# Two latent buffers, loads on ScalarE's queue, and a new order of the output products

**Trace summary.** The page is one execution under the profiler, slowest core; times in us unless marked ns, Lnnn a source line. Parts: engine busy times, 40 slices in busy tenths (PEclk is TensorE's granted clock), DMA queues, the critical chain, the costliest instruction groups (busy, mean ns, idle before and its releaser), DMA issues.

```text
span 769.2 us, 12510 instructions
## 1 busy us (share of the span) xinstructions
PE 732.6 (95%) x4260; PEld 598.6 (78%) x4260; DVE 473.8 (62%) x840; ACT 364.6 (47%) x696; POOL 281.2 (37%) x250
## 2 busy tenths in 40 slices
PE   8779999899999999999889999999999999999997
PEld 8766767676776866766568888888788888888886
DVE  5788868787786867866746353534565664536233
ACT  3548566666657657465754233332233333333221
POOL 7676767576675766564732000000001000000000
PEclk9999999999999999999999999999999999999999
DMA  9143424224142232414201300000000000000000
GB/s 303 27 118 83 110 54 119 45 67 119 37 125 54 59 105 50 109 46 115 55 15 49 138 1 1 0 0 1 1 1 0 1 1 0 28 1 27 1 28 28
DMA packets 51785, 40.79 MB, mean 53 GB/s; under 512 B 32401, under 2 KB 40209, under 8 KB 51601
## 3 DMA queue, kind: packets, MB, share of 16 engines
q1 hardware_dynamic: 51584, 39.75, 19.1%
q10 hardware_dynamic: 144, 0.33, 0.1%
HBM read 26.16 MB, written 2.23 MB: 37 GB/s over the span
## 4 chain that ended last, share of the span: by engine, by line
PE 87%; DVE 7%; issue 4%; POOL 1%; ACT 0%; DVEq 0%; SPq 0%; ACTq 0%; POOLq 0%
PE ps L83 20%; PE ps L84 20%; PE ps L85 19%; PE ps L439 8%; PE ps L422 7%; PE ps L396 3%; PE ps L295 3%; DVE Qt L926 2%; PE ps L384 1%; DVE negmax L907 1%; PE ps L383 1%; PE ps L301 1%; PE ps L589 1%; DVE QT_lo L813 1%; PE ps L330 1%
## 5 line engine op out<-in xcount | busy, mean ns | idle before, releaser
L1057 DVE SCALAR_TENSOR_TENSOR htmp<-ps,silu 128x512 f32<-128x512 f32 x64 | 44.3, 692 | 141.0 <-PE ps L85 131.5
L907 DVE TENSOR_REDUCE negmax<-ps 128x4 fp32r<-128x1024 f32 x64 | 78.2, 1222 | 62.8 <-PE ps L396 62.0
L1257 POOL TENSOR_TENSOR mrstd<-mvare,half 128x4 f32<-128x4 f32 x12 | 16.4, 1367 | 265.7 <-DVE mvare L1034 265.7
L626 ACT ACTIVATE H_hi<-htmp 128x512 fp32r<-128x512 f32 x80 | 50.6, 632 | 128.2 <-DVE htmp L1057 128.2
L774 ACT ACTIVATE silu<-ps 128x512 f32<-128x512 f32 x80 | 47.8, 598 | 106.4 <-PE ps L85 106.4
L1170 POOL TENSOR_TENSOR Qt<-Qt,turned 128x512 f32<-128x512 f32 x64 | 83.3, 1301 | 30.5 <-issue 19.9
L1218 POOL TENSOR_TENSOR rows_s<-rows_s,sprod 128x768 f32<-128x768 f32 x40 | 75.3, 1882 | 44.2 <-ACT sprod L626 44.2
L675 ACT ACTIVATE E<-ps 128x512 f32<-128x512 f32 x128 | 72.4, 591 | 20.7 <-PE ps L85 15.7
L926 DVE TENSOR_TENSOR Qt<-ps,cs_s 64x1024 f32<-64x1024 f32 x63 | 77.4, 1228 | 2.9 <-PE ps L384 1.0
L84 PE MATMUL ps<-Wd_lo,H_hi 128*128 128x256 f32 x256 | 72.4, 283 | 0.0
L85 PE MATMUL ps<-Wd_hi,H_lo 128*128 128x256 f32 x256 | 72.4, 283 | 0.0
(11 more groups left out here) (164 smaller groups left out, 1863.9 us busy)
## 6 DMA issues: line engine op xcount, KB each, us to landing
rB<-rdram SPq DMA_DIRECT2D x64, 128.0 KB, 3.0
turned<-Qt SPq DMA_DIRECT2D x126, 64.0 KB, 2.0
basis_s<-in_basis SPq DMA_DIRECT2D x8, 768.0 KB, 4.3
Wn<-rows_s SPq DMA_DIRECT2D x8, 384.0 KB, 5.7
X<-in_x SPq DMA_DIRECT2D x8, 256.0 KB, 3.2
QT_hi<-negmax SPq DMA_DIRECT2D x128, 1.0 KB, 2.0
wo_s<-in_wo SPq DMA_DIRECT2D x4, 512.0 KB, 4.0
out_x<-X SPq DMA_DIRECT2D x4, 512.0 KB, 2.9
```

Of the source, the lines that this page charges most:

```text
L626: return act.activation(dst, src, ACT.Copy, **kw)
L907: dve.tensor_reduce(negmax[:, n % 2, :, :], ps[:, 0:2, :].rearrange("p i (j k) -> p i j k", k=SEQ), AX.X, ALU.max, negate=True).then_inc(m ...
```

**Timings so far.**

| what | value |
|---|---|
| time, median of 3 runs | 774.65 us (772.13 to 776.79) |
| time of the profiled execution | 771.42 us |
| span of the profiled execution | 769.2 us |
| TensorE busy | 732.6 us (95%) |
| VectorE busy | 473.8 us (62%) |
| ScalarE busy | 364.6 us (47%) |
| GpSimd busy | 281.2 us (37%) |
| TensorE busy in 20 to 40 us, 40 to 60 us | 15.58 us, 16.55 us |
| TensorE busy in 240 to 280 us, 360 to 400 us | 37.35 us, 34.59 us |
| TensorE busy in 480 to 600 us | 120.00 us |
| rows_s to Wn, DMA from issue to landing | 5.7 us median, 8 times |

**Reference program.**

```python
x = hidden_states                                    # (8, 256, 256) float32
# attention on n = layernorm(x); 16 heads, 128 plain + 64 rotary columns
q_latent = layernorm(n @ q_a_w.T, w, b)              # 192 wide
q_nope   = q_latent @ q_b_w.T
q_rope   = rope(q_latent @ q_rope_w.T)
kv_latent, k_rope = split(n @ kv_a_w.T)              # 64 + 64
kv_latent = layernorm(kv_latent, w, b)
k_nope, v = split(kv_latent @ kv_b_w.T)
probs = softmax(concat(q_nope, q_rope) @ concat(k_nope, rope(k_rope)).T * scale)
x = x + (probs @ v) @ o_w.T
# feed-forward: weights by Catmull-Rom interpolation of 2033 control points
gate_w, up_w, down_w = (spline(cp) for cp in (gate_cp, up_cp, down_cp))
x = x + (silu(n @ gate_w.T) * (n @ up_w.T)) @ down_w.T
# convolution block
x = x + ((n @ W_in_x.T @ conv_w.T) * D * silu(n @ W_in_z.T)) @ W_out.T
# feed-forward block again
```

**Change tried.** The latent tiles ql1 and ql2 get a second buffer, picked by the parity of the batch, and the copy into them waits for the query products of the batch before the last. The loads of the spline basis, of the inputs of later batches and of the output weights, and the store of the spline rows, are issued on ScalarE's queue instead of SyncE's, the row store in the first step of the next batch. In even steps the output product stands in front of the values. In the last four steps the key scores stand behind both. The low part of the queries (q_rest) is made for step n+2 at the end of VectorE's step n, after the rotation, instead of for step n+1 at its start. In step 3 the turns of the next latents stand at the end, and the first output weights are joined a step later. At the start, three pieces of weight work are reordered.

```diff
--- before.py
+++ after.py
@@ -130,8 +130,8 @@
         cosT = one(attn, "cosT", [P, TT, ROPE])
         sinT = one(attn, "sinT", [P, TT, ROPE])
         xaT = pair(attn, "xaT", [P, KT, SEQ])
-        ql1 = pair(attn, "ql1", [P, SEQ])
-        ql2 = one(attn, "ql2", [P, SEQ], F32R)
+        ql1 = pair(attn, "ql1", [P, 2, SEQ])
+        ql2 = one(attn, "ql2", [P, 2, SEQ], F32R)
         zq = one(attn, "zq", [P, TT, QL])
         xn = one(attn, "xn", [P, TT, HID])
         kr = one(attn, "kr", [P, TT, 2, ROPE])
@@ -369,6 +369,8 @@
             def query(t, dq, bank=Q):
 
                 idx = dq % PAIRS
+                par = (t.b + dq // PAIRS) % 2
+                z_hi, z_lo, z2 = ql1[0][:, par, :], ql1[1][:, par, :], ql2[:, par, :]
                 if idx == 0:
                     t.need(pe, f_lo, 5, 5 * (dq // 8) + (5 if dq else 4))
                 if t.b == 0 and dq in (0, 4):
@@ -379,9 +381,9 @@
                     t.need(pe, qnope_done, 8, dq)
                 for j in range(2):
                     h, cols = 2 * idx + j, bank[:, j * SEQ:(j + 1) * SEQ]
-                    f32r_matmul3(pe, cols, Wq1[0][:, h, :], Wq1[1][:, h, :], ql1[0][:], ql1[1][:], True, False)
-                    pe.matmul(cols, lhsT=Wq2s[:, h, :], rhs=ql2[:], start=False, stop=False, skip_group_check=True)
-                    last = pe.matmul(cols, lhsT=Wq2l[:, h, :], rhs=ql2[:], start=False, stop=True, skip_group_check=True)
+                    f32r_matmul3(pe, cols, Wq1[0][:, h, :], Wq1[1][:, h, :], z_hi, z_lo, True, False)
+                    pe.matmul(cols, lhsT=Wq2s[:, h, :], rhs=z2, start=False, stop=False, skip_group_check=True)
+                    last = pe.matmul(cols, lhsT=Wq2l[:, h, :], rhs=z2, start=False, stop=True, skip_group_check=True)
                 last.then_inc(q_full, 1)
 
             def row_scores(n, i):
@@ -466,9 +468,6 @@
                     turn_k(t, 1)
                 if s == 3 and 1 <= b < NB - 1:
                     turn_q(t, 1)
-                if n == 3:
-                    turn_k(t, 1)
-                    turn_q(t, 1, U)
                 if n + 1 < LAST:
                     row_scores(n + 1, 0)
                     row_scores(n + 1, 1)
@@ -477,21 +476,26 @@
                     key_scores(n, 1)
                 if n + LEAD < LAST:
                     query(t, s + LEAD)
-                if 0 < n < LAST and n % 2 == 0:
+                if 0 < n < LAST - 4 and n % 2 == 0:
                     key_scores(n, 0)
                     key_scores(n, 1)
+                if n == PAIRS // 2 + 2:
+                    join_output(3)
+                if n % 2 == 0 and 0 <= (n - 6) // 2:
+                    output((n - 6) // 2)
                 if n % 2 == 0 and 0 <= n // 2 - 1 < GROUPS:
                     values(n // 2 - 1)
-                if n % 2 == 0 and 0 <= (n - 6) // 2:
-                    output((n - 6) // 2)
-                if 0 < n < LAST and n % 2 == 1:
+                if 0 < n < LAST and (n % 2 == 1 or n >= LAST - 4):
                     key_scores(n, 0)
                     key_scores(n, 1)
+                if n == 3:
+                    turn_k(t, 1)
+                    turn_q(t, 1, U)
                 if n == 1:
                     latents(t, 1, 0)
                     latents(t, 1, 1, O)
-                if 2 <= n <= PAIRS // 2 + 1:
-                    join_output(n - 2)
+                if 3 <= n <= PAIRS // 2 + 1:
+                    join_output(n - 3)
                 if s == 4 and b + 2 < NB:
                     turn_x(t, 2)
                 if s == 5 and b + 2 < NB:
@@ -643,10 +647,10 @@
 
             def split_q(t, dj, bank=F, sooner=0):
                 t.need(act, f_full, 5, 5 * dj + 5 - sooner)
-                if dj:
-                    t.need(act, q_full, 8, 8)
-                copy(ql1[0][:], bank[:, 0:SEQ])
-                copy(ql2[0:QK2, :], bank[0:QK2, SEQ:2 * SEQ]).then_inc(f_hi, 1)
+                t.need(act, q_full, 8, 8 * (dj - 1))
+                par = (t.b + dj) % 2
+                copy(ql1[0][:, par, :], bank[:, 0:SEQ])
+                copy(ql2[0:QK2, par, :], bank[0:QK2, SEQ:2 * SEQ]).then_inc(f_hi, 1)
 
             def query_weights_rope(g):
 
@@ -693,6 +697,31 @@
                 for w in range(3):
                     last = copy((rows_s if m == 0 else sprod)[:, w, :], basis_s[:, m, :], scale=ctrl_s[:, w, m:m + 1])
                 last.then_inc(tap_mul, 1)
+
+            def load_taps(b):
+
+                if b > 0:
+                    act.wait_ge(tap_mul, b * TAPS)
+                act.dma_start(basis_s[:].rearrange("p m c -> p (m c)"), basis[b]).then_inc(basis_loaded, 16)
+                act.dma_start(ctrl_s[:], ctrl[b]).then_inc(basis_loaded, 16)
+
+            def rows(b):
+
+                if b == 0:
+                    act.wait_ge(bo_kept, PAIRS // 2)
+                act.wait_ge(tap_add, (b + 1) * (TAPS - 1))
+                act.dma_start(Wn[:, :, b, :], rows_s[:]).then_inc(rows_kept, 16)
+
+            def next_x(b):
+
+                tiles = slice(b * TT, (b + 1) * TT)
+                act.dma_start(X[:, :].rearrange("p (t d) -> p t d", d=HID)[:, tiles, :],
+                              x.rearrange("t p d -> p t d")[:, tiles, :]).then_inc(x_loaded[b], 16)
+
+            def output_heads(r):
+
+                heads = slice(4 * r, 4 * r + 4)
+                act.dma_start(wo_s[:, heads, :], wo[:, heads, :]).then_inc(o_loaded[r], 16)
 
             def q_nope(t, dq, bank=Q):
                 t.need(act, q_full, 8, dq + 1)
@@ -719,38 +748,51 @@
                     split_x(t, 1)
                 if s == 2 and 1 <= b < NB - 1:
                     split_k(t, 1)
+                if 4 <= n <= PAIRS // 2 + 2:
+                    output_weights(n - 4)
+                if n + 2 < LAST:
+                    q_split(n + 2)
+                if n < 4:
+                    output_heads(n)
+                if n == 1:
+                    next_x(2)
+                if s == 5 and b + 3 < NB:
+                    next_x(b + 3)
+                if s == 0 and b >= 1 and n < LAST:
+                    rows(b - 1)
                 if s == 3 and 1 <= b < NB - 1:
                     split_q(t, 1)
-                if n == 3:
-                    split_k(t, 1)
-                    split_q(t, 1, U)
-                if 3 <= n <= PAIRS // 2 + 2:
-                    output_weights(n - 3)
-                if n + 2 < LAST:
-                    q_split(n + 2)
                 if s == 5 and b + 2 < NB:
                     split_x(t, 2)
                 if n + LEAD < LAST:
                     q_nope(t, s + LEAD)
+                if n == PAIRS // 2 + 2:
+                    output_weights(3)
+                if s == 7 and n + 1 < LAST:
+                    load_taps(b + 1)
                 if s == 2 and b >= 1 and b + 2 < NB:
                     x_norm(t, 2)
                 taps = [m for m in range(TAPS) if n < LAST and tap_step(b, m) == s]
                 for m in taps:
                     if n % 2 == 0 and s > 0:
                         tap_products(t, m)
-                if 0 < n < LAST and n % 2 == 0:
+                if 0 < n < LAST - 4 and n % 2 == 0:
                     exps(n, 0)
                     exps(n, 1)
                 if n % 2 == 0 and 0 <= n // 2 - 1 < GROUPS:
                     u_copy(n // 2 - 1)
-                if 0 < n < LAST and n % 2 == 1:
+                if 0 < n < LAST and (n % 2 == 1 or n >= LAST - 4):
                     exps(n, 0)
                     exps(n, 1)
                 for m in taps:
                     if n % 2 == 1 or s == 0:
                         tap_products(t, m)
                 if n == 3:
+                    split_k(t, 1)
+                    split_q(t, 1, U)
                     x_norm(t, 2)
+                if n == LAST - 1:
+                    rows(NB - 1)
                 if n == LAST:
                     split_mx(Step(0, 0), 0, 0)
                 for u in units_at(n):
@@ -790,6 +832,7 @@
             query_weights_rope(0)
             query_weights(0, 0)
             query_weights(0, 1)
+            load_taps(0)
             split_q(t0, 0, ST0, 1)
             split_k(t0, 0, 1)
             x_norm(t0, 1)
@@ -875,8 +918,9 @@
 
             def split_q(t, dj, bank=F, sooner=0):
                 t.need(dve, f_hi, 3, 3 * dj + 3 - sooner)
-                minus(ql1[1][:], bank[:, 0:SEQ], ql1[0][:])
-                minus(ql2[QK2:P, :], bank[0:QK2, SEQ:2 * SEQ], ql2[0:QK2, :]).then_inc(f_lo, 1)
+                par = (t.b + dj) % 2
+                minus(ql1[1][:, par, :], bank[:, 0:SEQ], ql1[0][:, par, :])
+                minus(ql2[QK2:P, par, :], bank[0:QK2, SEQ:2 * SEQ], ql2[0:QK2, par, :]).then_inc(f_lo, 1)
 
             def query_weights(g, part):
 
@@ -891,6 +935,7 @@
 
                 heads = slice(0, HG)
                 dve.wait_ge(wqr_hi, 1)
+                dve.wait_ge(z_done, 2)
                 minus(Wq1[1][:, heads, KVL:P], wqr1_s[:, heads, :], Wq1[0][:, heads, KVL:P])
```

(29 more changed lines are left out.)

**Predicted.** The prediction took TensorE to bound the kernel, busy for 732.6 of 769.2 us. Its terms, 4 + 4 + 4 - 3 = 9 us off 774.65 us, gave 765.5 us, with a range of 757 to 773 us.

**Outcome.** Change in run time: +0.99%.

The changed kernel takes 781.05 us (median of 4 runs, 779.9 to 782.06); the kernel before took 773.39 us in the runs of the same comparison. The ratio is 1.0099, with a 95% interval of 1.0074 to 1.0124. The kernel became slower by about 1%, where 765.5 us was forecast.

The account below looks back on a forecast made before the run.

Parts of the forecast that it names:

- TensorE bounds the attention: Whole kernel: TensorE busy 732.6 of 769.2 us; only idle time winnable, about 8 us before 60 us, some 20 us until 400.
- Moving the loads to ScalarE's queue gives little: Second step of a batch: VectorE's row statistics, which stay, set the wait, so moving the loads gains little; no size given.
- First steps: Kernel start: waits of 2.09 us for query weights and 3.18 us for folded value weights shrink by reordered work; 4 us won.
- Two latent buffers: Every fourth step of a batch: latent copied during the maxima, easing a 1.12 us stand; about 0.7 us in six batches, 4 us.
- Last steps: Kernel end: waits of 2.21 and 1.77 us before key scores; earlier QT_lo and key scores behind the values win 4 us.
- The output in front of the values costs 3 us through late sums: Odd steps: usum copy some 1.9 us later holds up reciprocal and rotation; hidden except in the last two batches, 3 us lost.
- The strongest way to the other side: All 32 odd steps: late reciprocal holds the rotation 0.7 us, 22 us against 12 won, giving 785 us; chance of slower 0.10.

**Why the prediction was wrong.**

The forecast was 9 us faster; the kernel became 7.7 us slower (781.05 against 773.39 us). The main cause of the measured outcome is the place at which the spline basis load is issued. On ScalarE's queue the 768 KB load starts 0.04 to 0.7 us ahead of the 1 KB transfer that carries the row maxima for the first step of the next batch, where it used to start 3.2 to 4.2 us behind it. The small transfer lands in 4.5 to 5.9 us instead of 1.9 to 2.3 us (before the change, up to 3.6 us in the last three batches), TensorE stands for 2.1 to 3.0 us before the key scores, and in four of seven batches its clock falls to the lower level for a while around the end of the stand. Put back on SyncE's queue alone, with all else of the change kept, the kernel took 758.5 us (ratio to before 0.9807, 0.9778 to 0.9836), against 781.05 us (1.0099) with it on ScalarE's. The two ratios differ by 2.9% of 773 us, some 22 us.

The prediction, step by step:

- *TensorE bounds the attention, and only its idle time can be won, about 8 us of it before 60 us.* Half right. The idle time did decide, but busy time could be lost too: the same matmuls took 4.0 us longer, with stretches at the lower clock. The 8 us are the idle time between 20 and 60 us; before 60 us it is 11.0 us.
- *Moving the loads to ScalarE's queue gives little,* a term that the sum left out. This step failed. It looked at what SyncE's queue would be freed from, and at a wait in the second step of a batch that VectorE's statistics would keep. It did not ask when the loads would now start and which transfers they would meet. With the move alone, on the kernel before, the time was 790.3 us (ratio 1.0204), 2.0% longer. The wait in the second step was misread as well: with the loads moved it disappeared, and 4.5 us came back over seven batches. It had been the next step's maxima transfer, caught behind the same load and the row store. In the third batch, in the kernel before, its second half was issued at 133.3 us and took 4.5 us to land, and the key scores started at 137.95 us.
- *First steps, 4 us won.* Mis-sized. The two stands of 2.09 and 3.18 us went, but stands of 1.63 and 2.23 us came in their place, the second for the latents that the change itself makes later. The ninth of the 64 row maxima started at 79.68 us before and at 80.02 us after, so nothing was left of it by then.
- *Two latent buffers, 0.7 us in each of six batches, 4 us in all.* Right in its mechanism, and near in size: the copy is done during the maxima, and the stand of 1.12 us became 0.56 us six times, 3.4 us.
- *Last steps, 4 us won.* Right in its mechanism, and somewhat too small: from the start of the 61st of the 64 maxima to the end of the span the changed kernel took 387.9 us against 393.4 us before, 5.5 us less. With the loads alone moved it was 392.7 us, so the gain comes from the other parts. Which of them gives it was not taken apart.
- *The output in front of the values costs 3 us through late sums.* The mechanism is there (VectorE waited 6.1 us in 11 waits for the sums, before 1.9 us in two; in the step shown the copy came 1.2 us later against the maxima, and not 1.9 us), but TensorE's loss is small: with the values put in front again the kernel took 779.67 us, 1.4 us less, which the intervals don't separate.
- *The strongest way to the other side* was named as the late reciprocals, at 785 us. The time came out near that number for another reason.

The parts that the sum did count gave together just what was forecast: with all loads and the row store back on SyncE's queue the kernel took 764.74 us against 773.78 us, 9.0 us less (ratio 0.9873, 0.9823 to 0.9922). That the total agrees is in part luck, since its terms were off both ways: nothing instead of 4 us in the first steps, 5.5 instead of 4 us in the last ones.

With the basis load alone put back, 14.4 us were won (758.53 against 772.95 us). The two intervals (0.9778 to 0.9836 here) overlap a little. The traces put most of the difference in the second step of a batch: over seven batches these steps took 34.3 us here and 39.8 us with everything back on SyncE's queue. There TensorE stood before the key scores for up to 2.1 us, behind a row store issued 1.1 us after the basis load; here the row store is issued early, on ScalarE's queue, and these stands are gone. So a part of the bundle of moves does gain, but no run has the row store alone moved, and this stays an inference.

The page "DMA: Bandwidth & Descriptors" of the Trainium skill, section "Issuing engines are not separate DMA queues", says that DMAs of the scalar, sync and gpsimd engines "ultimately run on the same 16 DMA engines and interleave with each other". The first half agrees with the trace: the load on ScalarE's queue held the transfer on SyncE's for 2.8 us. The same page, under "Queues, rings and completion order", has each DMA engine take turns between the queues packet by packet, by which one would look for a 1 KB transfer to pass a 768 KB load on another queue early. The trace doesn't show that: the small transfer's first packet started 2.9 to 3.5 us after issue (1.2 us before the change), when the load's packets were nearly through, and it landed 4.5 to 5.9 us after issue, so the measurement decides. What holds the small packets back is open.

**What to carry to other kernels.**

Moving a large load to another engine's queue moves its moment, and here this counted for more than the queue: list the small transfers that something waits for, and put the load behind them, not a few tenths of a microsecond ahead. For every transfer on the critical path, compare its slack (here some 3.7 us from issue to use, of which 2.0 us are needed) with the time that the largest load near it takes (here 4.6 us). When a bundle of changes comes out slower, move its parts back one at a time before the rest is given up: here one call out of the whole bundle (the basis load, with the small load behind it) turned 2% faster into 1% slower.

**What the runs showed of the hardware.**

- Pairs of 1 KB transfers, 0.6 us apart on one queue, took 3.9 to 6.2 us each to land when the first was issued 0.04 to 1.1 us behind a 768 KB load on the other queue. With the first issued 1.0 us ahead of the load, both landed in 1.9 to 2.0 us; in one batch, with 1.35 us, one of the pair still took 6.1 us. With the load issued 0.2 us behind the second, the first took 1.9 us and the second 5.6 us.
- The small transfer's own packets waited, and not only the sign that it had landed: its first packet started 1.2 us after issue with no load ahead of it, 2.9 to 3.5 us after issue in the changed kernel, with the load 0.04 to 0.7 us ahead, and 2.2 to 2.3 us after it with the load 1.1 us ahead.
- A 384 KB store issued 0.6 us behind the second of such a pair did not delay it (1.9 to 2.0 us in the batch shown).
- Single stands of TensorE of 2.1 to 3.0 us were sometimes followed by stretches at the lower clock and sometimes not: after the stand of 2.14 us that ended at 180.95 us the windows of 4 us had 0.76 and 0.81, after the one of 2.08 us that ended at 134.49 us they had 1.00. Where it happened a batch lost 3.4 to 3.9 us, elsewhere 1.3 to 3.2 us.
